# Two graph attention layers: the first preparation in three parts with two tiles converted in it, the second begun in layer 0's last rounds, half of the normalised rows by GpSimd

**Profiler page.** One profiled execution on the slowest core, in us unless ns is written; L12 is line 12 of the kernel. 1 busy time (PEld: TensorE's weight loads), 2 busy tenths in 40 slices (PEclk: granted clock), 3 DMA queues, 4 the chain that ended last, 5 costly groups with the idle time before them and its releaser, 6 DMA issues.

```text
span 1468.6 us, 75909 instructions
## 1 busy us (share of the span) xinstructions
PE 1277.3 (87%) x31819; PEld 1126.8 (77%) x31947; DVE 1265.5 (86%) x2313; ACT 1041.0 (71%) x2064; POOL 1.5 (0%) x11
## 2 busy tenths in 40 slices
PE   2827889999999999999999898967699999999996
PEld 1615778888888887888888787855499999999895
DVE  5877689999999999999999999634699999999996
ACT  2835567766777766767676676539599989998885
POOL 0000000000000000000000000000000000000000
PEclk9967899999999999999999999999899999999998
DMA  7048899999999999999999999430133334233332
GB/s 238 1 200 326 281 323 383 370 357 374 382 368 386 362 383 367 368 392 357 380 372 361 387 363 357 155 112 1 51 104 91 116 116 119 84 118 114 114 86 73
DMA packets 114312, 363.20 MB, mean 247 GB/s; under 512 B 11504, under 2 KB 44528, under 8 KB 81392
## 3 DMA queue, kind: packets, MB, share of 16 engines
q1 hardware_dynamic: 114160, 361.02, 68.3%
HBM read 319.03 MB, written 41.94 MB: 246 GB/s over the span
## 4 chain that ended last, share of the span: by engine, by line
PE 46%; DMA 19%; DVE 15%; issue 10%; ACT 7%; SPq 1%; DVEq 1%; ACTq 0%
DMA arena<-in_adjB 18%; PE ps L821 16%; PE ps L808 9%; PE ps L720 5%; DVE arena L1354 4%; DVE arena L1329 4%; PE ps L741 3%; PE ps L715 3%; PE ps L682 3%; DVE mx L1363 2%; ACT arena L1012 2%; ACT arena L917 2%; PE ps L670 2%; PE ps L714 1%; SPq L422 1%
## 5 line engine op out<-in xcount | busy, mean ns | idle before, releaser
L741 PE MATMUL ps<-arena 128*128 128x129 f32 x2048 | 247.0, 279 | 6.9 <-issue 6.9
L821 PE MATMUL ps<-arena 128*128 128x129 f32 x2048 | 243.9, 277 | 1.1 <-issue 1.1
L741 PEld LDWEIGHTS ps<-arena 128*128 128x128 f32 x2048 | 238.6, 194 | 7.0 <-issue 7.0
L998 ACT ACTIVATE arena<-ps 128x512 f32<-128x512 f32 x256 | 153.2, 598 | 127.1 <-PE ps L682 127.1
L1329 DVE TENSOR_SCALAR arena<-arena 128x2048 fp8e4<-128x2048 int32 x192 | 234.9, 1225 | 6.7 <-PE ps L697 2.7
L821 PEld LDWEIGHTS ps<-arena 128*128 128x128 f32 x2048 | 235.7, 193 | 1.2 <-issue 1.2
L1502 DVE TENSOR_SCALAR arena<-arena 128x128 f32<-128x128 f32 x768 | 202.9, 345 | 23.8 <-issue 14.8
L992 ACT ACTIVATE arena<-ps 128x512 f16<-128x512 f32 x256 | 153.7, 601 | 53.3 <-PE ps L670 53.0
L1021 ACT ACTIVATE arena<-arena 128x2048 fp8e4<-128x2048 int32 x64 | 122.3, 1911 | 95.5 <-DMA arena<-in_adjB 95.0
L1363 DVE TENSOR_REDUCE mx<-ps 128x1 f32<-128x1024 f32 x128 | 155.8, 1217 | 35.6 <-PE ps L720 35.1
L720 PEld LDWEIGHTS ps<-arena 128*128 128x128 f16 x2048 | 137.6, 99 | 62.6 <-issue 3.2
(11 more groups left out here) (166 smaller groups left out, 1397.7 us busy)
## 6 DMA issues: line engine op xcount, KB each, us to landing
arena<-in_adjB SPq DMA_DIRECT2D x256, 1024.0 KB, 7.3
sel_pick<-arena SPq DMA_DIRECT2D x64, 256.0 KB, 9.5
sel<-arena SPq DMA_DIRECT2D x64, 256.0 KB, 9.4
arena<-sel_pick SPq DMA_DIRECT2D x64, 256.0 KB, 3.8
arena<-sel SPq DMA_DIRECT2D x64, 256.0 KB, 2.8
x_t<-in_x SPq DMA_DIRECT2D x64, 64.0 KB, 8.0
x_mid<-y_t SPq DMA_DIRECT2D x64, 64.0 KB, 8.3
arena<-x_mid SPq DMA_DIRECT2D x8, 512.0 KB, 4.8
```

Of the source, the lines that this page charges most:

```text
L741: last = nc.tensor.matmul(pv_ps, p_T[:, s * P:(s + 1) * P], v_sel[:, b, s, :], start=False, stop=(s == SB - 1), skip_group_check=True)
L821: last = nc.tensor.matmul(xv_ps[b], w_msk[:, b, s, :], x1_sel[:, b, s, 0:VW], start=False, stop=(s == SB - 1), skip_group_check=True)
```

**Old kernel.**

| | us |
|---|---|
| median of 3 runs | 1470.82 (1470.57 to 1471.58) |
| the profiled execution | 1470.29, its span 1468.6 |
| busy: PE, DVE, ACT, POOL | 1277.3, 1265.5, 1041.0, 1.5 |
| granted clock, 90 to 110 us | 0.50 |
| 60 to 70 us: busy PE, DVE, ACT | 8.92, 7.71, 8.89 of 10 |
| 100 to 110 us: busy PE, DVE, ACT | 0.82, 7.26, 2.40 of 10 |
| 1025 to 1030 us: busy PE, DVE, ACT | 4.23, 2.96, 4.71 of 5 |
| 1045 to 1050 us: busy PE, DVE, ACT | 1.55, 2.37, 0.00 of 5 |

**Computes.**

```python
h = relu(layernorm(x))
e = (h @ Ws) @ (h @ Wt).T                    # layer 0
x = x + softmax(where(adj > 0, e, NEG)) @ (h @ Wc)
h = relu(layernorm(x))
Wh = h @ W                                   # layer 1
e = leaky_relu((Wh @ a1)[:, None] + (Wh @ a2)[None, :], 0.2)
x = x + elu(softmax(where(adj > 0, e, NEG)) @ Wh)
```

**Change tried.** Preparation 0 works its statistics in three parts (tiles 0 to 15, 16 to 31, 32 to 63) and starts on a part when its statistics are done. Of each group of four tiles, ScalarE makes two and GpSimd two (without the relu, which moves into the copy of the transpose; that copy goes from VectorE to ScalarE and sums the rows as well). Adjacency tiles 0 and 1 are converted and tile 0's picks made between the groups, and steps 0 and 1 of the sweep no longer do that. x is handed over a second time in an order in which a partition's rows are contiguous, and x_mid is stored in that order. In the sweep's last two steps the weights of layer 1 are turned and the statistics of tiles 0 to 47 are made; preparation 1 begins without waiting for the last rows. The first two loads of the selection are issued before the decision.

```diff
+        SPANS = [((0, 16), (16, 32), (32, 64)), ((0, 48), (48, 64)), ((0, TILES),), ((0, TILES),)]
+        BEFORE = [0, 3, 5, 6]
+        EARLY = 2
+        PREFIX_AT = (11, 15)
...
-                    sp.dma_start(x_all[mode][:, q * n:(q + 1) * n, :],
-                                 src[q * n * P:(q + 1) * n * P, :].rearrange("(t p) d -> p t d", p=P)
-                                 ).then_inc(xall_in[q], 16)
+                    rows = slice(q * n, (q + 1) * n)
+                    sp.dma_start(x_all[mode][:, rows, :], src[:, rows, :]).then_inc(xall_in[q], 16)
...
-                sp.dma_start(x_mid[bass.ts(t, P), :], y_t[:, b, :]).then_inc(y_out[b], 16)
+                sp.dma_start(x_midB[:, bass.ds(t, 1), :].rearrange("p o d -> p (o d)"), y_t[:, b, :]
+                             ).then_inc(y_out[b], 16)
...
+            for t in range(2):
+                load_selection(t, t)
...
+            def make_h(G, b, mode):          # GpSimd
+                tiles = range(G * NGRP + 2, G * NGRP + NGRP)
...
+                for i, tile in enumerate(tiles):
+                    last = nc.gpsimd.tensor_scalar(h_sb[mode][:, b, (2 + i) * P:(3 + i) * P], x_all[mode][:, tile, :],
+                                                   rstd[:, 2, tile:tile + 1], rstd[:, 3, tile:tile + 1],
+                                                   ALU.mult, ALU.add)
+                last.then_inc(h_pool, 1)
...
             def tile_step(i, b):             # TensorE
+                if isinstance(i, int) and i == TILES + 2:
+                    pe.wait_ge(m_evac, TILES * 2)
+                    turn_weights(0, mg_ps)
+                if isinstance(i, int) and i == TILES + 3:
+                    score_vectors(0, mg_ps)
...
-            pe.wait_ge(y_ready, TILES)
-            score_weights(0)
+            pe.wait_ge(k_evac, TILES * 4)
+            pe.wait_ge(v_evac, TILES * 4)
+            pe.wait_ge(wa_ready, 1)
             prepare(1)
...
-                for i in range(NGRP):
+                for i in range(2 if mode < 2 else NGRP):
...
+            def first_preparation():         # ScalarE
+                deviations(0, 0)
+                for G in range(2):
+                    rows(G, 0)
+                for G in range(2):
+                    copy_hT(G, G, 0)
+                deviations(0, 1)
+                for G in range(PREP):
+                    if G + 2 < PREP:
+                        rows(G + 2, 0)
+                    high_parts(G, G % 2, 0, 0)
+                    if G == 3:
+                        deviations(0, 2)
+                    if G + 2 < PREP:
+                        copy_hT(G + 2, G % 2, 0)
+                    if G == 4:
+                        convert(0, 0)
+                    if G == 9:
+                        convert(1, 1)
...
+            def first_preparation():         # VectorE
+                for q in range(2):
+                    all_moments(0, q)
+                    variances(0, q)
+                    scales(0, q)
+                all_moments(0, 2)
+                for G in range(PREP):
+                    low_parts(G, G % 2, 0, 0)
+                    if G == 0:
+                        all_moments(0, 3)
+                    if G == 1:
+                        variances(0, 2)
+                        scales(0, 2)
+                    if 4 <= G <= 6:
+                        convert(0, 0, G - 4)
+                    if G == 7:
+                        indicate(0, 0)
+                    if 8 <= G <= 10:
+                        convert(1, 1, G - 8)
+                    if G == 11:
+                        make_pick(0, 0)
+                    if G == 12:
+                        indicate(1, 1)
+                    if G == 13:
+                        mean_sum()
...
             def tile_step(i, b):             # VectorE
+                if isinstance(i, int) and i == TILES + 2:
+                    dve.wait_ge(mg_done, TILES * 2)
+                    turn_weights(0, mg_ps)
+                    variances(1, 0)
+                if isinstance(i, int) and i == TILES + 3:
+                    score_vectors(0, mg_ps)
+                    scales(1, 0)
...
+            def second_preparation():        # VectorE
+                variances(1, 1)
+                scales(1, 1)
...
+                for G in range(PREP):
+                    high_low_rows(G, G % 2, PREP)
+                    if G == 4:
+                        graph_bounds()
```

More of the change, by code:

```diff
@@ L460, in tile_io @@
                     sp.wait_ge(y_out[1], 16 * (3 * TILES // 8))
-                    load_rows(x_mid, 1, range(3))
-            load_rows(x, 0)
+                    load_rows(x_midB, 1, range(3))
+                if isinstance(i, int) and i == 4:
+                    sp.wait_ge(mean_ready, 1)
+                    sp.dma_start(w_sb[:, 0, :], W1).then_inc(w_in, 16)
+            load_rows(xB, 0)
             load_weights()
@@ L478, in _, with load_selection @@
             sp.wait_ge(pick_out[1], 16 * (TILES // 2))
-            def selected_keys():
[L481 to L488, removed]
+            def load_selection(t, b):
+                wait(sp, xg_done, t * 6 - 6)
+                sp.dma_start(pick_w[:, b, :], sel_pick[bass.ds(t, 1), :, :].rearrange("o p n -> p (o n)")
+                             ).then_inc(pick_ld[b], 16)
+                wait(sp, w_ready, t * 2 - 2)
+                sp.dma_start(m_in[:, b, :], sel[bass.ds(t, 1), :, :].rearrange("o p n -> p (o n)")
+                             ).then_inc(m_ld[b], 16)
+            for t in range(2):
+                load_selection(t, t)
+            def selected_keys():
                 def batch_io(j, u):
-                    load_selection(j * STEPS + u, u % 2)
+                    if j or u >= 2:
+                        load_selection(j * STEPS + u, u % 2)
                     if u == 6:
-                        rows = bass.ts(j, CW)
                         wait(sp, y8_ready, j)
-                        sp.dma_start(x8[:, :, :], x_mid[rows, :].rearrange("(n p) d -> p n d", p=P)
-                                     ).then_inc(x8_in, 16)
+                        sp.dma_start(x8[:, :, :], x_midB[:, bass.ts(j, STEPS), :]).then_inc(x8_in, 16)
                         if not isinstance(j, int) or j:
@@ L566, in _ @@
             nc.gpsimd.memset(bounds[:, :], 0.0).then_inc(const_pool, 1)
+            def make_h(G, b, mode):
+                tiles = range(G * NGRP + 2, G * NGRP + NGRP)
+                for k, (lo, hi) in enumerate(SPANS[mode]):
+                    if lo <= tiles[0] < hi:
+                        pool.wait_ge(rstd_ready, BEFORE[mode] + k + 1)
+                pool.wait_ge(xall_in[G // 4], 16 * (mode + 1))
+                wait(pool, hT_ps_ready, mode * PREP + G - 1)
+                for i, tile in enumerate(tiles):
[3 more added lines that the diff above has]
+                last.then_inc(h_pool, 1)
+            for mode in range(2):
+                for G in range(PREP):
+                    make_h(G, G % 2, mode)
             def mask(tau, m):
@@ L597, in transpose_h @@
                 pe.wait_ge(h_ready, G + base + 1)
+                if mode < 2:
+                    pe.wait_ge(h_pool, G + base + 1)
                 wait(pe, hT_ready, G + base - 1)
@@ L602, in transpose_h, with prefix @@
                 last.then_inc(hT_ps_ready, 1)
+            def prefix(t, dst):
+                pe.wait_ge(ind_ready, t + 1)
+                wait(pe, m_evac, t * 2 - 2)
+                nc.tensor.matmul(dst, tri[:, :], ind[:, :], start=True, stop=True).then_inc(pre_ready, 1)
             def project(G, b, base, mode):
@@ L607, in project @@
                 hT = hT_sb[mode][:, b, :]
+                if mode == 0 and G in PREFIX_AT:
+                    prefix(PREFIX_AT.index(G), early_ps)
                 if mode == 0:
@@ L637, in prepare @@
                 for b in range(2):
+                    if mode == 1 and b == 1:
+                        pe.wait_ge(y_ready, TILES)
                     project(b, b, base, mode)
@@ L746, in tile_step @@
                 a, c, d, cb = i - 2, i - 3, i - 4, 1 - b
-                if there(i, 1):
-                    prefix(i - 1)
+                if within(i, EARLY + 1, TILES + 1):
+                    prefix(i - 1, pre_ps)
+                if isinstance(i, int) and i == 2:
+                    pe.wait_ge(mean_ready, 1)
+                if isinstance(i, int) and i == 4:
+                    pe.wait_ge(rows_ready, 1)
+                if isinstance(i, int) and i == TILES + 2:
[3 more added lines that the diff above has]
+                    score_vectors(0, mg_ps)
                 if there(i, 3):
@@ L901, in all_keys @@
                 pe.wait_ge(g_y_ready, TILES)
-                score_weights(1)
+                turn_weights(1, aux_ps)
+                score_vectors(1, aux_ps)
+                pe.wait_ge(wa_ready, 2)
                 prepare(3)
@@ L958, in high_parts, with deviations, rows @@
```

(139 more changed lines are left out.)

99 lines of the change are left out of this document (34 added, 65 removed).

**Forecast.** The prediction took TensorE in the long sweep, left alone, to bound the kernel. Savings of 26 + 8 + 6 + 3 = 43 us, less about 1 us for disturbed order, gave 1429 us, 8 times in 10 between 1416 and 1444.

**Effect.** Change in run time: -3.2%.

The changed kernel takes 1426.41 us (median of 4 runs, 1419.15 to 1428.05) against 1471.2 us (1470.57 to 1473.75) on the same chip: a ratio of 0.9683, interval 0.9646 to 0.972, or 44.8 us less. In a second session it took 1422.5 against 1471.57 us, ratio 0.9665 (0.9643 to 0.9688).

What follows compares the result with a forecast made beforehand.

Steps and rivals of the forecast that it cites:

- First preparation and fill together: Start to the sweep's second step: preparation ends near 82 instead of 86 us, second step near 96 instead of 122; 26 us saved.
- fit into VectorE's slack: First preparation: conversions of two adjacency tiles were to fit into VectorE's slack, with the pace hardly changing.
- hardly changes: First preparation's pace per group: ScalarE goes from about 3.4 to 3.0 us, TensorE needs 3.2 us.
- TensorE's 3.2 us a group: First preparation: TensorE's need per group, (23.6 + 18.9 + 8.8) / 16 = 3.2 us.
- Start on the first quarter: First preparation: starting rows on the first quarter saves some 8 us, of which VectorE, busy elsewhere, gives back about half.
- Second preparation: 8 us by the early start and 6 us by the pace: After the sweep: three quarters ready near 982 instead of first row at 990.66, 8 us; groups from 2.97 to about 2.6, 6 us.
- 2.6 us a group: Second preparation: a group goes from 2.97 us, ScalarE bound, to about 2.6 us, TensorE bound.
- Selection's first load hidden behind the decision: Selection: its first load, 2.73 us, is hidden behind the decision, 3 us saved.
- The sweep is bound by TensorE: Long sweep: the kernel is bound by TensorE there, and the change leaves it alone.
- Slower, at 1525 us, if a GpSimd tile takes 3 us: Both preparations: groups take 6 us, 90 us more, earlier starts return 35; slower by over 0.2% had chance 0.04.

**Why the prediction was right, and where it was not.**

The forecast was 1429 us (42 us saved, range 1416 to 1444); measured were 1426.41 us, 44.8 us less than before, and 1422.5 us in a second session. The sum held, though several of its steps missed and partly cancelled; that they cancelled was luck.

The main cause is that the engines wait less in two stretches, and that the long sweep between them keeps its length. In the kernel before, the first rows of layer 0 were finished at 151.8 us, after the change at 124.3 us: 27.5 us. Of these, 12.7 us come from the two adjacency tiles converted inside the first preparation, and the other 14.8 us were there with these tiles left in the sweep: 12.6 us by a shorter preparation and 2.2 us behind it. From the last finished rows to the decision it was 66.1 us, then 46.9: 19.2 us, of which 11.4 us lie before the first group of the second preparation and 7.8 us in the pace of its groups. The two sweeps took 4.4 us more in this profile. That is 42.3 us, the difference of the two spans. A second profile of the changed kernel has the same gains, 27.3 and 19.0 us, and sweeps that take 2.3 us less than before, so the 4.4 us are scatter.

- **First preparation and fill together: 26 us forecast, 4 of them in the preparation and 22 behind it.** Measured 27.5 us: 3.6 in the preparation and 23.9 behind it, with the old waits of 11.00 and 8.76 us for adjacency blocks gone from the chain. So the sizes held. But the forecast said that the conversions "fit into VectorE's slack". They did not: with the tiles left in the sweep, the preparation's last group came at 72.7 us instead of 81.7, so they cost it 9.0 us, and what they save behind it is 21.7 us. Net they moved the first finished rows from 137.0 to 124.3 us, 12.7 us, and without them the kernel took 1434.2 us, 7.8 and 11.7 us more than the changed kernel's two medians. With tile 0 alone converted early the waits for the adjacency transfers are already gone (1427.2 us); tile 1 adds conversion and pick time, 7.0 us at the first finished rows, of which the times show 0.8 to 4.7 us.
- **A pace of the first preparation that "hardly changes".** The preparation's 3.6 us are the right number from wrong parts. Without the conversions it is 12.6 us shorter than before (72.7 against 85.3). The failed step is TensorE's 3.2 us a group, taken from the sum of its lines' busy times: without the conversions two groups take 5.6 us, 2.8 us each, with TensorE busy 25.07 of 26 us, against 3.36 us before. (From the first to the last group it is 49.6 us against 49.8 all the same, since the first groups, begun 12.4 us earlier, wait for the rest of the statistics.) Summed over the lines, with the transposes of only 14 of the 16 groups, the busy times gave 51.3 us from 30 to 85 us; the engine's own busy time in that stretch was 46.3 us, as the instructions overlap. The pace before was not TensorE's either: the chain went through ScalarE's evictions and VectorE's sums and copy of the transpose (0.60 and 0.61 us in every second group), and with the copy on ScalarE no VectorE instruction stands in it from 39 to 65 us.
- **Start on the first quarter: 8 us, half of it given back.** Almost all of it was given back. With the statistics in one part the first group came 9.2 us later, the last 1.9 us and the first finished rows 0.4 us later. In the changed kernel TensorE is busy only 4.50 us from 25 to 35 us, while VectorE works on the other quarters; with the statistics in one part it was 9.81 us.
- **Second preparation: 8 us by the early start and 6 us by the pace.** With the statistics made only after the last rows were stored and loaded again it took 55.6 instead of 46.9 us from the last rows to the decision, 8.7 us; with GpSimd's half given to ScalarE 56.7 us, 9.8 us, of which 8.0 are pace. The step that was mis-sized is again TensorE's need, 2.6 us a group: the last of 16 groups starts 35.2 us after the first, 2.35 us a group against 2.87 before. The chain there runs on TensorE without a gap from 964.2 to 992.6 us.
- **Selection's first load hidden behind the decision: 3 us.** Failed: 0.5 us at most. The forecast took away the 2.73 us load and did not ask what would end the wait next. It was VectorE's ten small operations that split the mean rows, which begin only behind the decision and end 3.4 us after it started.
- **The sweep is bound by TensorE.** The traces do not bear this out: from 240 to 480 us the DMA engines are busy 99 to 100% in both kernels and TensorE 93 to 95%, and the largest entry in the chain of that stretch is the adjacency loads, 36 and 41% of it. Which of them sets the pace is not shown. It did no harm, since the change left the sweep alone.
- **Slower, at 1525 us, if a GpSimd tile takes 3 us.** It takes 0.45 us, median of 64. ScalarE needs 0.51 us for one of its tiles.

The three-part start and the hidden selection load thus brought little, and the early conversion 12.7 of its 22 us; a shorter TensorE group than was read from the busy times made up for them.

TensorE's granted clock has a part in the fill that the forecast left out. Before the change TensorE was nearly idle from 90 to 110 us (1.03 of 20 us) and its clock stood at 0.50 of full speed, the 1.2 GHz level, and 32 of the picking products took 1.04 us at 118.4 us (clock 0.53) and 0.63 us at 124.6 us (clock 1.00). After the change the clock was 0.50 from 86 to 90 us, 0.99 from 90 to 100 and 0.52 from 100 to 110. How much of the 23.9 us this makes was not separated.

Left open is how the 12.6 us of the shorter first preparation divide between the rows' new order in memory, the copy moved to ScalarE and GpSimd's half. With GpSimd's half undone alone the preparation's last group came 4.0 us later; the other two were not undone.

**What to carry to other kernels.**

Before a long stretch in which one resource is nearly saturated (here the DMA engines at 99%), look for the time in which that same resource idles while something else prepares, and pull work forward into it. But charge that work to the engine it lands on: "slack" read as a mean is not free where each group's chain passes through that engine, and here 9.0 of 21.7 us went back that way. A need read by adding up the busy times of an engine's lines can be too high; compare it with the engine's own busy time in the stretch. For each wait that is hidden, read which one ends last after it: a 2.73 us load was worth 0.5 us because another chain ended almost as late. And a start that is moved forward is worth what is still left of it at the end of the stage.

**What was not expected of the hardware.**

- The order of x in memory mattered. The old load reads rows of 512 bytes, the new one 8 KB at a stretch for each partition. In the first 17 us of the kernel before, 4.11 MB went in 2053 packets, 2 KB each on average; in the first 12 us of the kernel with the statistics in one part, 4.03 MB went in 540. While x is loaded, the DMA engines moved about 290 GB/s with the old order, with all engines busy (0.9 or more in nearly every slice), and 374 to 480 GB/s with the new one. With the statistics in one part in both, the first normalised rows were begun at 21.9 us instead of 25.3, and the first transpose at 23.0 us instead of 27.1, where GpSimd's half of the rows has a share too. The Trainium skill, DMA: Bandwidth & Descriptors, section Specifications, gives 512 bytes as the smallest transfer for line rate; here rows of 512 bytes fell short of what longer runs reached, and the measurement decides.

The transfer rates in 40 slices of the first 28 us, first of the kernel before, then of the one with the statistics in one part:

```profile
GB/s 0 0 0 67 102 336 345 287 290 296 293 284 290 290 296 293 287 287 287 296 293 290 287 287 279 228 165 351 410 386 421 445 445 398 421 480 386 398 445 468
```

```profile
GB/s 0 0 140 117 374 410 386 468 421 421 386 480 410 410 445 445 421 310 240 131 316 421 375 410 445 433 398 445 445 398 433 445 433 356 252 48 0 0 0 0
```

- GpSimd's tensor_scalar on 128 x 128 float32, with a scale and a bias per partition, is no slower here than ScalarE's activation, by the medians of 448 and 506 ns (source lines of the kernel after):

```profile
L965 ACT ACTIVATE arena<-arena,rstd x64: 477/506/538, 11.9 to 991.8; 128x128 f32<-128x128 f32 x64
L589 POOL TENSOR_SCALAR arena<-arena,rstd x64: 443/448/1478, 11.9 to 989.0; 128x128 f32<-128x128 f32 x64
```

It left at its length the one VectorE operation that was compared: the 512-column subtraction of the first preparation has a median of 684 and 678 ns in two profiles of the kernel after, and of 678 ns without GpSimd's tiles. The Trainium skill, GPSIMD Engine Reference, section 4.1 Engine selection, calls operations of one input on GpSimd "roughly line-rate". The 448 ns do not speak against it; no run here measures the line rate itself.
- After the change TensorE's first transpose waits for neither rows nor statistics: the first rows are begun at 11.9 us, and the chain up to 14.87 us is a 9.35 us load of 1 KB, the score vectors of layer 1, issued behind the row loads.
